# A scan and attention kernel on eight cores: separate product buffers, sums that end their tile, an earlier gate, and a reordered attention entry and exit

## The diff under test

GpSimd's products of C get a ring of three buffers (hc_g), so the states of its scans need two buffers; the copies of the states' last columns no longer precede the product. All products of a tile are added at the tile's end; add_skip and turn_back of the next step, and copy_y on ScalarE, then come ahead of every scan's work. The gate stands behind the fourth scan instead of the sixth, and gated tiles lie in a ring of seven. Projections of the next chunk leave the first three slots of a tile free. Output sums and layer-norm steps have other slots, and the first output sum of a chunk starts in the last tile. The third output sum of the last chunk runs within the last tile, in another bank. In attention, the first group's operands are split piece by piece, with the low part of wq on VectorE; the last group's projection is done for two windows beforehand, then for one window, and then for the last one, which takes its last heads by a fourth matmul without a move. The diff, cut to its core:

```diff
-LAG, LAG_V, LAG_G = 3, 2, 5
+LAG, LAG_V, LAG_G = 4, 2, 5
-IN_AT, IN_SLOTS = (22, 41, 59), (18, 18, 19)
+QUIET = 3
+IN_SLOTS = [g for g in range(22, 78) if g % NS >= QUIET]
-COPY_Y_AT, TURN_AT, GATE_AT = 1, 4, 5
+GATE_AT, PACK_AT = 3, 5
+OUT_EARLY = (87, 88, 90, 92, 94)
+DT_AT = (4, 4, 4, 4, 4, 5)
...
 # GpSimd
-                nc.gpsimd.tensor_tensor(h[:, at, :], h[:, at, :], cc[:, BY_C.index(n), :], ALU.mult)\
+                nc.gpsimd.tensor_tensor(hc_g[:, e % RP, :], h[:, h_slot(m, n), :], cc[:, BY_C.index(n), :], ALU.mult)\
...
 # ScalarE, body
                 for d in range(ND):
+                    copy_y(i, d)
                     for n in range(NS):
-                        if n == COPY_Y_AT:
-                            copy_y(i, d)
...
 # TensorE, body
                     add_skip(i, d)
+                    turn_back(i, d)
                     for n in range(NS):
-                        if n == TURN_AT:
-                            turn_back(i, d)
+                        if q == NCH and d == ND - 1 and n in THIRD_OUT_AT:
+                            last_out_step(2, THIRD_OUT_AT.index(n))
...
-                        if n < LAG_V and d > 0 and n - LAG_V + NS in BY_DVE:
-                            add_state(i, d - 1, n - LAG_V + NS)
-                        if n < LAG_G and d > 0 and n - LAG_G + NS in BY_POOL:
-                            add_state(i, d - 1, n - LAG_G + NS)
+                    for n in range(NS):
+                        if n in BY_POOL and n >= NS - LAG_G:
+                            add_state(i, d, n)
+                        if n in BY_DVE and n >= NS - LAG_V:
+                            add_state(i, d, n)
...
 # attention, VectorE at the entry
-            scale_first()
-            upper_bits(0, 0)
-            low_first()
+            split_first(0)
+            nc.vector.tensor_tensor(split["wq"][1][:], space["wq"][:, :, 0:NQ, :], space["wq_upper"], ALU.subtract)\
+                .then_inc(s_wlo, 1)
+            for j in range(1, NJ):
+                split_first(j)
...
 # attention, TensorE in the last group
+                if g == NAT - 1:
+                    for j in range(NJ):
+                        project_packed(j)
                 turn(g, NT - 1)
...
+                    project_window(0, NT - 2, last_bank[0][:, PACKED:CH - P])
                 weigh(g, NT - 1)
             groups(body)
+            for j in range(1, NJ):
+                project_window(j, NT - 2, last_bank[j][:, PACKED:CH - P])
             for j in range(NJ):
-                project(NAT - 1, 1, j)
+                project_window(j, NT - 1, last_window[j][:, 0:P])
```

More of the change, by code:

```diff
@@ L61 @@
 LAST_ADDED = max(BY_DVE + BY_POOL)
-RB, RH, RD = 6, NHS, 4
+RB, RD = 6, 4
+RH, RP = 2, 3
 PB = 2
@@ L69 @@
 TURN_STATE_AT, TIMES_CT_AT = (8, 10, 13), (8, 12, 14)
-LAG, LAG_V, LAG_G = 3, 2, 5
[L72 to L77, removed]
-IN_AT, IN_SLOTS = (22, 41, 59), (18, 18, 19)
-COPY_LATER, SILU_LATER = 0, (9, 6, 3)
-X_AT, COPY_X_AT, TURN_C_AT, COPY_CT_AT, SCALE_AT = (78, 80, 81), 82, 85, 91, (86, 89, 94)
-COPY_Y_AT, TURN_AT, GATE_AT = 1, 4, 5
-DT_AT, SOFTPLUS_EXP_AT, SOFTPLUS_CLAMP_AT, SOFTPLUS_LOG_AT, DT_X_AT = 5, 5, 10, 7, 14
+LAG, LAG_V, LAG_G = 4, 2, 5
+MEAN_AT, CENTRE_AT, SQUARE_AT = 3, (5, 6, 8), (5, 6, 8)
+VAR_AT, RSTD_AT, NORM_AT, LN_AFFINE_AT = 10, 11, (13, 15, 17), (14, 16, 18)
+OUT_EARLY = (87, 88, 90, 92, 94)
+OUT_AT = ((None,) * len(OUT_EARLY) + (5,), (8, 8, 9, 9, 11, 12), (19, 19, 20, 20, 21, 21))
+YG = ND + 1
+RESIDUAL_AT = (7, 14, 23)
+QUIET = 3
+IN_SLOTS = [g for g in range(22, 78) if g % NS >= QUIET]
+SILU_AT = (48, 64, 80)
+X_AT, COPY_X_AT, TURN_C_AT, COPY_CT_AT, SCALE_AT = (78, 79, 83), 84, 86, 91, (86, 89, 94)
+GATE_AT, PACK_AT = 3, 5
+DT_AT = (4, 4, 4, 4, 4, 5)
+SOFTPLUS_EXP_AT, SOFTPLUS_CLAMP_AT, SOFTPLUS_LOG_AT, DT_X_AT = 5, 10, 7, 14
 SUM_AFTER = 11
 RING = NS + 1
+SPARED_FOR = SUM_AFTER + 2
 def ring_at(m, n):
+    if m == NCH * ND - 1 and n == NS - 1:
+        return m * RING + SPARED_FOR
     return m * RING + n + (n > SUM_AFTER)
@@ L115, in step_at @@
 def step_at(k, j):
-    third, before = k // 6, sum(steps_of(n) for n in range(k % 6)) + j
-    return IN_AT[third] + IN_SLOTS[third] * before // sum(steps_of(n) for n in range(6))
+    before = sum(steps_of(n) for n in range(k)) + j
+    return IN_SLOTS[len(IN_SLOTS) * before // sum(steps_of(n) for n in range(18))]
 def copy_at(k):
-    return step_at(k, steps_of(k) - 1) + COPY_LATER
+    return step_at(k, steps_of(k) - 1)
 AFFINE_STEPS = 1 + 1 + 3 + 1 + 2
@@ L302, in scan_layer, with h_slot, kept @@
         RX = len(x_slots)
+        def h_slot(m, n):
+            if n in BY_POOL:
+                return (m * NPL + BY_POOL.index(n)) % RH
+            return RH + BY_TURN.index(n)
+        def kept(e):
+            return e // NPL * NHS + BY_H.index(BY_POOL[e % NPL]) + 1 + NHS
         def bank(name):
@@ L514, in body @@
                         load_xj(i, d + 1)
-                    if d == 0:
+                    if d == 0 and i == 0:
                         load_residual(i)
@@ L782, in copy_ct @@
                     act.wait_ge(s_ht, (q - 1) * (ND * NTN) + NTN)
-                turned = p_g[1][:, 0:NT * 64].rearrange("p (b c) -> p b c", c=64)
+                turned = p_g[0][:, 0:NT * 64].rearrange("p (b c) -> p b c", c=64)
                 nc.scalar.activation(ct[:, q % 2], turned[:, :, 32 + NS:64], ACT.Copy).then_inc(s_ct, 1)
@@ L883, in body @@
                                 copy_in(q, k)
-                            if k % 6 == 5 and g == copy_at(k) + SILU_LATER[k // 6]:
-                                silu(q, k // 6)
+                        if g in SILU_AT:
+                            silu(q, SILU_AT.index(g))
                         if g == COPY_X_AT:
@@ L991, in scan @@
                     if n in BY_POOL:
[L992 to L996, removed]
+                        before = m * NPL + BY_POOL.index(n) - RH
+                        dve.wait_ge(s_hcg, before + 1 + NPL)
+                        if before >= 0:
+                            dve.wait_ge(s_stg, kept(before))
+                    else:
+                        if m:
+                            dve.wait_ge(s_tm, (m - 1) * NTN + BY_TURN.index(n) + 1)
+                        dve.wait_ge(s_stg, m * NHS + k + 1)
+                    nc.vector.tensor_tensor_scan(h[:, h_slot(m, n), :], psum, dbx[:, e % RB, :], state_h[:, d, k:k + 1],
                                                  ALU.mult, ALU.add).then_inc(s_scan, 1)
@@ L1255, in project_x @@
                 if third == 0:
-                    pe.wait_ge(s_iev, q * 18 + 17 if q else ND - 1)
+                    pe.wait_ge(s_iev, q * 18 + 17 if q else ND)
                 pe.wait_ge(s_si, q * 6 + 2 * third + 1 if q else third + 1)
                 for t in range(third * 2, third * 2 + 2):
-                    last = nc.tensor.matmul(p_g[1][0:64, :], wx[:, t, :], xc[:, t, :], start=t == 0, stop=t == ND - 1)
+                    last = nc.tensor.matmul(p_g[0][0:64, :], wx[:, t, :], xc[:, t, :], start=t == 0, stop=t == ND - 1)
                 if third == 2:
@@ L1274, in out_step @@
                 if t == 0 and j == 0:
[L1275 to L1278, removed]
+                    pe.wait_ge(s_iev, i * 18 + 18)
                 elif t == 0:
-                    pe.wait_ge(s_lnd, min(i * 6 + 12, NCH * 6))
-                last = nc.tensor.matmul(p_g[OUT_BANK[j]][:], wout[:, t, j, :], yg[:, t, :],
+                    pe.wait_ge(s_res, i * NJ + j + NJ)
+                if j == 0:
+                    pe.wait_ge(s_gate, (i - 1) * ND + t + 2 + C_ONE)
+                last = nc.tensor.matmul(p_g[1][:], wout[:, t, j, :], yg[:, ((i - 1) * ND + t) % YG, :],
                                         start=t == 0, stop=t == ND - 1)
-                if t == ND - 1:
+                if j == NJ - 1:
+                    last.then_inc(s_yr, 1)
+                elif t == ND - 1:
                     last.then_inc(s_om, 1)
@@ L1290, in last_out_step @@
                     if j == 2:
-                        pe.wait_ge(s_gate, NCH * ND + C_ONE)
-                        pe.wait_ge(s_ht, NCH * ND * NTN + NTN)
+                        at = (NCH * ND - 1) * NDV + BY_DVE.index(SUM_AFTER + 1 - RD)
+                        pe.wait_ge(s_stv, at + 1 + C_STV)
                 pe.wait_ge(s_gate, (NCH - 1) * ND + t + 2 + C_ONE)
-                last = nc.tensor.matmul(last_out[j][:], wout[:, t, j, :], yg[:, t, :], start=t == 0, stop=t == ND - 1)
+                last = nc.tensor.matmul(last_out[j][:], wout[:, t, j, :], yg[:, ((NCH - 1) * ND + t) % YG, :], start=t == 0, stop=t == ND - 1)
                 if t == ND - 1:
@@ L1318, in add_state @@
                     pe.wait_ge(s_hcg, m * NPL + k + 1 + NPL)
-                    product, used = h[:, BY_H.index(n), :], s_hgf
+                    product, used = hc_g[:, (m * NPL + k) % RP, :], s_hgf
                 for b in range(NT):
@@ L1345, in turn_c @@
                 for b in range(NT):
```

(75 more changed lines are left out.)

116 lines of the change are left out of this document (60 added, 56 removed).

## The computation

```python
# x: (4, 384, 64, 64); _gn is a normalisation over groups of 12 channels and all pixels
x = x + scan_layer(_gn(x))        # 4096 tokens, 384 -> 2 x 768 channels, 16 states
x = x + attention_layer(_gn(x))   # 8 heads of 48, windows of 64 tokens

# scan_layer
xn = layernorm(xs) * ln_w + ln_b
xb, z = split(xn @ in_proj_w.T)
xc = silu(conv4(xb) + conv_b)
dt, Bm, Cm = split(xc @ x_proj_w.T)
dt = softplus(dt @ dt_w.T + dt_b)
h = exp(dt * A) * h + (dt * xc) * Bm      # for each of 16 states n, along 4096 tokens
y = sum over n of (h * Cm) + xc * D
out = (y * silu(z)) @ out_proj_w.T
# attention_layer
out = softmax(q @ k.T * scale) @ v        # in each window and head
out = out @ proj_w.T + proj_b
```

## Baseline

| | us |
|---|---|
| median of 3 runs | 1791.14 |
| lowest, highest | 1748.61, 1814.84 |
| profiled execution: time, span (core 1) | 1776.51, 1774.7 |
| cores 0 to 3 of it: median span, granted clock | 1771.9, 0.851 |
| cores 4 to 7 of it: median span, granted clock | 1733.1, 0.910 |
| core 5 of it: span, granted clock | 1740.0, 0.903 |
| core 5, 120 to 1530: VectorE busy | 1299.2 of 1410 |
| core 1, 600 to 800 (clock 0.79): TensorE busy, VectorE busy | 192.1, 175.7 of 200 |
| core 5, 400 to 800 (clock 0.96): TensorE, VectorE, GpSimd busy | 344.6, 371.6, 369.5 of 400 |

### Profiler output for the unedited kernel

The page is one execution under the profiler, slowest core; times in us unless marked ns, Lnnn a source line. Parts: engine busy times, 40 slices in busy tenths (PEclk is TensorE's granted clock), DMA queues, the critical chain, the costliest instruction groups (busy, mean ns, idle before and its releaser), DMA issues. The chain is left out here.

```text
span 1774.7 us, 23766 instructions; the slowest of 8 cores (1729.9 to 1774.7 us)
## 1 busy us (share of the span) xinstructions
PE 1528.5 (86%) x7276; PEld 964.6 (54%) x7276; DVE 1489.9 (84%) x1757; ACT 1242.0 (70%) x3011; POOL 1348.6 (76%) x745
## 2 busy tenths in 40 slices
PE   1879998999899989999999879987998676658996
PEld 0346555565556655565656545554554554537763
DVE  5469889888889888988989899989999999974664
ACT  1477887778867886788678877887688757634421
POOL 0069989799989888988889898999899989950100
PEclk9777887888788877887789989998999887779998
DMA  7270128011710153013511271127111730120011
GB/s 230 71 209 23 38 63 230 30 48 36 228 58 27 57 156 109 34 62 98 175 36 36 85 208 37 42 75 218 36 42 56 219 99 18 48 75 18 25 47 41
DMA packets 40750, 152.89 MB, mean 86 GB/s; under 512 B 6613, under 2 KB 6837, under 8 KB 34222
## 3 DMA queue, kind: packets, MB, share of 16 engines
q1 hardware_dynamic: 40046, 148.22, 27.6%
q0 software_dynamic: 576, 3.15, 0.5%
HBM read 113.85 MB, written 35.13 MB: 84 GB/s over the span
## 5 line engine op out<-in xcount | busy, mean ns | idle before, releaser
L1139 POOL TENSOR_TENSOR dbx<-u,bb 128x1024 f32<-128x1024 f32 x384 | 902.7, 2362 | 3.9
L739 ACT ACTIVATE p_da<-dt,neg_a 128x512 f32<-128x512 f32 x768 | 525.4, 688 | 12.7 <-DVE dt L974 3.2
L996 DVE TENSOR_TENSOR_SCAN h<-p_da,state_h,dbx 128x512 f32<-128x512 f32 x384 | 485.3, 1270 | 46.3 <-ACT p_da L739 24.2
L986 DVE TENSOR_TENSOR_SCAN p_da<-p_da,state_v,dbx 128x512 f32<-128x512 f32 x384 | 484.4, 1277 | 14.3 <-ACT p_da L739 10.0
L1150 POOL TENSOR_TENSOR h<-h,cc 128x512 f32<-128x512 f32 x240 | 305.3, 1272 | 138.0 <-ACT state_h L776 102.4
L1321 PEld LDWEIGHTS p_yt<-ident,hc_v 128*128 128x128 f32 x1536 | 219.4, 162 | 134.6 <-issue 103.4
L1321 PE MATMUL p_yt<-ident,hc_v 128*128 128x128 f32 x1536 | 276.0, 314 | 13.1 <-DVE hc_v L1006 13.0
L1234 PE MATMUL p_g<-xs,win 128*128 128x512 f32 x504 | 273.0, 664 | 0.0
L1006 DVE TENSOR_TENSOR hc_v<-cc,p_da 128x512 f32<-128x512 f32 x384 | 253.0, 668 | 2.6 <-PE p_yt L1321 2.4
L1230 PE MATMUL p_g<-xb,cdiag 128*128 128x512 f32 x336 | 188.2, 666 | 0.0
L1321 PE MATMUL p_yt<-ident,h 128*128 128x128 f32 x960 | 175.0, 314 | 0.0
(11 more groups left out here) (180 smaller groups left out, 2021.2 us busy)
## 6 DMA issues: line engine op xcount, KB each, us to landing
bb<-bc_spill SPq DMA_DIRECT2D x32, 1024.0 KB, 14.9
cc<-bc_spill SPq DMA_DIRECT2D x16, 1024.0 KB, 12.3
xc_spill<-xc SPq DMA_DIRECT2D x24, 512.0 KB, 2.8
xj<-xc_spill SPq DMA_DIRECT2D x48, 256.0 KB, 4.8
zj<-z_spill SPq DMA_DIRECT2D x48, 256.0 KB, 2.8
z_spill<-zt SPq DMA_DIRECT2D x22, 512.0 KB, 4.7
cc<-bc_spill SPq DMA_DIRECT2D x8, 768.0 KB, 16.8
xc<-in_x SPq DMA_DIRECT2D x8, 768.0 KB, 16.6
```

What stands on the lines that cost most here:

```text
L739: nc.scalar.activation(p_da[ring_at(m, n) % RD][:], dt[:, d % 2, :], ACT.Exp, scale=neg_a[:, d, n:n + 1])\
L986: nc.vector.tensor_tensor_scan(psum, psum, dbx[:, e % RB, :], state_v[:, d, k:k + 1], ALU.mult, ALU.add).then_inc(s_scan, 1)
L996: nc.vector.tensor_tensor_scan(h[:, k, :], psum, dbx[:, e % RB, :], state_h[:, d, k:k + 1], ALU.mult, ALU.add).then_inc(s_scan, 1)
L1139: nc.gpsimd.tensor_tensor(dbx[:, (m * NS + n) % RB:(m * NS + n) % RB + PB, :], both, bb[:, n:n + PB, :], ALU.mult)\
```

## A guess before measuring

VectorE was taken to pace the scan, busy 1,299 of 1,410 us; gains at gate, exponentials, GpSimd and joints summed to about 60 us off 1748.61, so 1690. It predicted 1698 us, range 1660 to 1752.

## Measured

New time over old: 0.9661, so faster.

The kernel after takes 1698.75 us (median of 10 runs); the ratio to the kernel before is 0.9661, 95% interval 0.958 to 0.9741. Most runs of the kernel before had a die at a lower granted clock and took about 1800 us; the ratio leaves such runs out.

What follows compares the result with a forecast made beforehand.

Steps and rivals of the forecast that it cites:

- I take 35 of the 53 us: Scan tiles, core 5: copying and turning back the sum first cuts VectorE's 53.4 us of gate waits by 35.
- And 8 of the 19: Scan tiles, core 5: VectorE's 19.4 us of waits for ScalarE's exponentials fall by 8 us.
- 0 to 5: Scan: GpSimd's separate products remove waits on GpSimd, said not to end last; gain 0 to 5 us.
- Splitting piece by piece should save about 5: Attention's entry: first matmul waits 14.01 us behind three 2.2 us bit-mask steps beside GpSimd's weight work; about 5 us saved.
- I take 8: Exit: last projection starts 6.55 us idle after a move of heads, then runs 10.93; projecting three windows beforehand gains 8 us.
- "3" for the third output sum: Joint after the scan: moving the third output sum into the tile gains 3 us.
- The way to the other side: Scan at clock 0.8: TensorE waits 1.3 us in each of 48 tiles, kernel about 1810 us; slower given 0.06.
- cores at a lower clock will get less: Whole kernel: cores at a lower clock gain less than the about 60 us summed; no size given.

## Looking back

### Why the prediction was right in its number, and where its steps missed

**The main cause.** VectorE sets the pace of the scan, and its waits there shrank: from 67.3 to 46.7 us over nearly six chunks in the traces, 178.0 to 174.4 us a chunk. It took several parts together: separate product buffers, the new order at the tile's edge, and what goes with it, the new slots of projections and outputs and a seventh buffer of gated tiles. The buffers alone gave 176.9 us a chunk; buffers and edge, with the old slots and six buffers, 177.2; the whole change with the old edge 182.1 (1747.87 us, ratio 1.0032 to before, all of the gain lost); the whole change with the products in place again took 1715.93 us, ratio 0.9847. Slots and seventh buffer were not tried apart. About 7 us more come from the last chunk (172.5 to 165.2), 5 from the joint to attention, and 10 from attention.

The forecast of 1698 us met 1698.75, and that closely by luck: its own sum gave 1690, and its terms were off in both directions.

**"I take 35 of the 53 us" of the gate's wait.** The mechanism was right: the copy of the sum moved ahead of state copies that wait for VectorE, and the gate's wait fell from 53.4 to 9.3 us on core 5, more than forecast.

**"And 8 of the 19" of the exponentials' wait.** Wrong in sign: 39.4 us in place of 19.4. The step that failed was to count waits of one engine as if each could be taken off by itself. In the stretch of nearly six chunks this wait went from 13.8 to 25.3 us with the separate buffers alone, which took away 20.8 us of short waits, while the gate's grew too (30.4 to 40.2), and to 31.7 with the whole change: where one wait goes, another takes its place. That VectorE comes to the exponentials earlier than ScalarE's queue, with its copies and softplus, delivers them is argued from this and not tried by itself. Against 43 us booked for the gate and the exponentials, all that was done to the scan brought 32.5 us by the medians of cores 4 to 7, part of it a higher clock, and some 27 on cores 6 and 7.

**GpSimd's separate products, counted as "0 to 5".** Too small even for the part by itself (1.1 us a chunk, 6.6 in six middle chunks), and far too small within the whole: with products in place again the kernel took 1715.93 us, 17 more. But the reason given, that GpSimd is not what ends last, was right in the middle chunks: with half of its products left out, 90 us less of its work in 1030 us, the chunk stayed at 174.3 us (174.4 with all of them). Only in the last chunk, which has no projections, did this save time (165.4 to 159.4 us). What is left is the coupling: a product in place waits for ScalarE's state copy, and the next scan into that buffer for TensorE to read the product. With products in place, one chunk at a granted clock of 0.96 had 6.9 us of GpSimd's waits for state copies and 6.0 us of short waits of VectorE that the profile puts down to no engine; both are gone with the separate buffers. That the one makes the other is argued.

**"Splitting piece by piece should save about 5" at attention's entry.** The first matmul came 3.1 us after the first scaling instead of 12.3, which is 9.2 earlier, but mostly by another way than the forecast's. It took the three bit masks before it for 2.2 us each. That is a mean over a merged row: one by one they took 0.41, 0.41 and 6.04 us, the last until GpSimd had made two products of the weight split, and the first scaling took 2.51 us beside a third such product, where a free one takes 0.53:

```profile
1557.44 6.04 DVE L1714 TENSOR_SCALAR x_upper<-cc 128x512 uint32<-128x512 uint32 x1
1558.01 2.62 POOL L1774 TENSOR_TENSOR wk_low<-win,bb 128x1152 fp32r<-128x1152 f32 x1
...
1560.58 2.61 POOL L1774 TENSOR_TENSOR wv_low<-win,bb 128x1152 fp32r<-128x1152 f32 x1
```

These two delays are 7.6 us. The change also holds GpSimd's weight products back until the first group is split, and makes the one of wq on VectorE; by these figures, an estimate, this is most of the 9.2 us, and the order by pieces the rest. The two were not tried apart.

Little of it was left: the first row maximum came 30.1 us after the first scaling instead of 31.0, so 0.9 us. TensorE stood 5.38 us, since ScalarE's copy of the first result lay behind a table load (moved there by the change), two weight copies, and the second group's scaling and high part in its queue; and after that pause its matmuls began 0.43 us apart again in place of 0.23.

**Three windows projected beforehand, "I take 8", at the exit, and "3" for the third output sum.** From the first row maximum to the end, 10.5 us less on core 5 (155.8 to 145.3): from the start of the last window's product with the values, 23.2 us became 9.0, while the windows before took 3.7 more. From the last scan's end to the first scaling, 19.0 to 15.1 us, 3.9 less. So the 16 us booked for the joints came out at 15, with the entry's miss made up by the exit.

**The way to the other side,** slower at a granted clock of 0.8 through waits of TensorE for the last products at each tile's end. These waits grew, from 12.2 to 26.4 us over the scan tiles of core 5 for VectorE's products, but not to the 1.3 us a tile feared, and VectorE's waits fell all the same. The outcome it named at that clock did come in part: as far as the traces show, the change brings nothing there. At 0.81 and 0.82 a middle chunk took 192.8 and 189.1 us in a second trace of the kernel after, against 187 to 189 at 0.78 to 0.81 before, and the first chunk, at 0.75 to 0.80 in both, 187 to 189 us against 183 to 185.5. Those waits of TensorE are 1.3 and 1.5 us in these two middle chunks, so they are not the reason; it stays open. The forecast had only "cores at a lower clock will get less".

### What to carry to other kernels

When engines hand work round in a ring of queues in fixed order, the waits of the pacing engine can't be added up as gains: take one away and see which wait comes next. Look at the busy share that is left (VectorE 95% of the middle chunks here) for the most that can still come. An order and the slots around it are one setting: half of it can cost more than none. Read a row that merges several instructions one by one before a sum rests on its mean: three masks of "2.2 us" were 0.41, 0.41 and 6.04. At a start, follow the second operation as well as the first; the queue that lets the first begin early may hold up what must come after it.

### What was not expected of the hardware

GpSimd's products held up VectorE's steps that read a single 128x512 tile. On core 5 before, the bit mask that began at 1557.44 ended at 1563.48, 0.29 us after the second of two weight products of GpSimd (2.62 and 2.61 us, back to back) ended at 1563.19; the first scaling, 2.51 us, ended 0.29 us after such a product too, at 1555.72 and 1555.43. After, two masks of the second group took 1.42 and 1.49 us and ended 0.28 and 0.29 us after the product beside them. Where no product ran beside it, a mask took 0.41 to 0.57 us. Such a step here lasted as long as GpSimd's work beside it.

The Trainium skill, "SBUF — State Buffer", section "SBUF: two separate sides", says that VectorE and GpSimd share a port pair, for which a GpSimd instruction contends with a VectorE instruction that is in a 2-port performance mode, or that has two inputs in SBUF while the GpSimd instruction reads SBUF; whichever starts first has the pair until it ends, and the other is blocked. The traces here agree with the blocking. That the first to start has the pair they do not show: by the profile the mask of 6.04 us began 0.57 us before the first of the two products. Nor do they show the mode in which a mask, with one input, runs.

A pause of TensorE cost more than its length here. In the entry after, on core 5, matmuls of the same shape began 0.23 us apart at 1516, and after the 5.38 us pause 0.43 us apart from 1522.9 to 1527.6, which is some 2.2 us more for eleven of them. The granted clock was still 1.00 from 1517 to 1520, with TensorE idle, 0.71 from there to the end of the pause, 0.50 from 1522.3 to 1527.6, with TensorE busy all the time, and 1.00 from 1530 on; the two spacings are its two levels, 1.2 and 2.4 GHz. The timeline, engine TensorE:

```profile
1516.08 0.39 PE L1868 MATMUL p_d<-x_high,wq_high 128*128 128x512 f32 x1
1516.31 0.39 PE L1868 MATMUL p_d<-x_low,wq_high 128*128 128x512 f32 x1
...
1523.30 0.63 PE L1868 MATMUL p_d<-x_high,wq_low 128*128 128x512 f32 x1
1523.73 0.63 PE L1868 MATMUL p_d<-x_high,wq_high 128*128 128x512 f32 x1
...
1528.14 0.40 PE L1868 MATMUL p_d<-x_high,wk_low 128*128 128x512 f32 x1
1528.38 0.39 PE L1868 MATMUL p_d<-x_high,wk_high 128*128 128x512 f32 x1
```

An engine that is busy 95% of a stretch need not pace it: GpSimd was busy 979 of 1030 us after, as long as VectorE, and with half of its products left out, at 889 us, the middle chunks stayed at 174.3 us.
